# GpSimd's pause inside a group of gathers: for the landing of two groups instead of for TensorE's sum of all four

## Chip, cores and metric

The kernel runs on one core of a Trainium2 chip. The metric is the device time of one execution in microseconds (us); lower is better. Everything is float32 apart from some one-hot tables in bfloat16.

## What is computed

A graph layer is followed by a mixture of experts, each with a residual, over N = 6250 nodes of 256 features and E = 206250 edges, which come sorted by their target `dst`. The stage that the change touches computes the middle of the graph layer:

```
hh = (x @ W).reshape(n, 8, 32)
s_src, s_dst = einsum(hh, a_src), einsum(hh, a_dst)
scores = leaky_relu(s_src[src] + s_dst[dst], 0.2)
e = exp(scores - segment_max(scores, dst)[dst])
alpha = e / segment_sum(e, dst)[dst]
out = segment_sum(hh[src] * alpha[:, :, None], dst)
```

After it come a residual, a layer norm, an ELU, and a mixture of 16 experts of which each node uses the two that its router picks.

## The kernel before

A first stage writes a table in HBM with one row of 272 floats (1088 bytes) for each node: its 256 projected features and 16 scores. The edge loop (stage 3, from L1251 on) then walks over 49 tiles of 128 target nodes. A tile owns a window of 34 chunks of 128 edges, in four groups of 9, 9, 8 and 8 chunks (`GROUPS`; NG is 4). In the text they are the first to the fourth group; the code numbers them g = 0 to 3.

For each chunk **GpSimd (POOL)** issues one indirect DMA, a *gather*, at L1265: it fetches the 128 table rows of the chunk's source nodes into the buffer `gat`, which has one place for each of the 34 chunks. The DMA adds 16 to the group's semaphore `landed[g]` once it has landed. GpSimd runs one tile ahead: while the other engines work on tile t-1, it gathers for tile t. Its order is a plain loop over the groups and their chunks. Before a group's first gather it waits for the group's indices (`idx_ready`, L1257) and for VectorE to have read the same group of the tile before out of `gat` (`msg_ready`, L1259). In the middle of every group, before gather number GROUPS[g] // 2 counting from 0 (the fifth), it waits once more, for TensorE's sum of the same group of the tile before (`sum_done`, L1262). Tile 0 is gathered by an earlier stage, at L882, so the loop gathers for 48 tiles: 1632 gathers. Tiles 1, 2 and 48 are unrolled, 3 to 47 are a hardware loop.

The other engines, for each group of each tile:

- **TensorE (PE)** looks up the target scores (L1349), and later multiplies the one-hot table with the messages and adds up in PSUM (L1363, the sum, whose end raises `sum_done`).
- **VectorE (DVE)** adds up the looked-up scores (L1395), waits for the whole group to have landed, adds source and target scores (L1399, the tile `both`: its first use of the gathered rows), takes the leaky ReLU (L1401), builds the one-hot table (L1407) and multiplies the gathered features with the weights (L1410, which raises `msg_ready`). Between the groups it closes the tile before (L1562 on).
- **ScalarE (ACT)** computes the exponentials (L1322, L1323) and turns the next tile's source numbers into indices (L1289, which raises `idx_ready`).
- **SyncE (SP)** writes 16 short lists for a finished tile (L1753), then fetches the next tile's targets, spread to all partitions, 1088 KB (`dst_row`, L1243), and the next edge numbers (L1235).

After the loop the experts' stage has two more indirect DMAs that the prediction uses: GpSimd gathers node rows (`xt`, L2010) and scatters results (`chosen`, L2019), and each scatter first waits until the one before has landed.

Of the kernel before, what the change touches and what calls it, by code (L numbers as in the profile page):

```python
# [44 lines left out]
GROUPS = (9, 9, 8, 8)  # L45
GSTART = (0, 9, 18, 26)
GMAX = max(GROUPS)
NG = len(GROUPS)
# [1119 lines left out]
def stage3(nc, opening, table, src_pad, dst_pad, dst_half, finish, node_iota, node_id, neg_main, dst_split, lo_i):  # L1168


    with ExitStack() as ctx:
# [26 lines left out]
        idx_ready, landed, rel_ready = opening.idx_ready, opening.landed, opening.rel_ready  # L1198
# [10 lines left out]
        sum_done, added = finish.sum_done, finish.added  # L1209
# [3 lines left out]
        def over_tiles(eng, body, link=None):  # L1213

            for t in range(DEPTH):
                body(t, t == 0, t)
            with eng.Fori(DEPTH, FULL) as it:
                if link:
                    link.loop(it, DEPTH, LINKS)
                body(it, False, DEPTH)  # L1220
            if link:
                link.end(FULL - DEPTH)
            body(FULL, False, DEPTH, True)

        @block.sync
        def _(sp):
            def window(t):
                return sp.value_load(lo_i[0:1, bass.ds(t, 1)], min_val=0, max_val=E)

            def edges(t):  # L1230
                lo = window(t)
                sp.wait_ge(cast_ready, t)
                sp.sem_inc(sp_turn, 1)
                for i, v in enumerate((src_pad, dst_pad)):
                    sp.dma_start(edges_i[i * WCH:(i + 1) * WCH, :],  # L1235
                                 v[bass.ds(lo, WIN)].rearrange("(r e) -> r e", e=P)).then_inc(edges_in, 16)

            def tile(t, head, old, last=False):
                if not head:
                    lo = window(t)  # L1240
                    sp.wait_ge(hotT_ready, t)
                    sp.sem_inc(sp_turn, 1)
                    sp.dma_start(dst_row[:, :], dst_half[bass.ds(lo, WIN)].unsqueeze(0).to_broadcast([P, WIN])).then_inc(row_in, 16)  # L1243
                if not last:
                    edges(t + 1)
                if old >= 3:
                    finish.record(sp, t - 3, sp_turn)

            over_tiles(sp, tile)

        @block.gpsimd  # L1251
        def _(pool):
            def tile(t, head, old, last=False):
                if head:
                    return
                for g in range(NG):
                    pool.wait_ge(idx_ready, t * NG + g + 1)  # L1257
                    pool.sem_inc(pool_turn, 1)
                    pool.wait_ge(msg_ready, (t - 1) * NG + g + 1)  # L1259
                    pool.sem_inc(pool_turn, 1)  # L1260
                    for k in range(GROUPS[g]):
                        if k == GROUPS[g] // 2:  # L1262
                            pool.wait_ge(sum_done, (t - 1) * NG + g + 1)
                            pool.sem_inc(pool_turn, 1)
                        pool.indirect_dma_start(gat[:, GSTART[g] + k, :], None, table,  # L1265
                                                bass.IndirectOffsetOnAxis(ap=idx[g][:, k:k + 1], axis=0)).then_inc(landed[g], 16)

            over_tiles(pool, tile)
# [1089 lines left out]
```

## Time and profile before

| | |
|---|---|
| time, 3 runs | median 2845.56 us (2843.28 to 2847.86) |
| the profiled execution | 2845.55 us, of which the span is 2843.8 us |
| mean granted TensorE clock over the span | 0.816 of full speed |
| the edge loop's gathers | from 175.6 us to 2217.5 us of the span |
| busy over the span | TensorE 63%, VectorE 58%, ScalarE 41%, GpSimd 65% |

The span goes from the first to the last instruction. A share of busy time is a mean over stages with different limits; which engine sets the pace of the edge loop is read from a stretch of that loop alone. In a row of a timeline the first two numbers are start and duration in us, and the bracket at the end tells how long the engine sat idle just before and what ended this. "issue" there means that nothing the profile shows was waited for.

### The profile page before, as it was taken

To read this page: it belongs to the slowest core of one execution; us is meant where nothing else is said; L and a number is where in the kernel's file an instruction comes from. 1 tells how busy PE (TensorE), PEld (TensorE's weight loads), DVE (VectorE), ACT (ScalarE), POOL (GpSimd) and SP (SyncE) were. 2 spreads that over 40 slices of the span, in tenths; PEclk is the share of its full clock that TensorE was granted. 3 is DMA by queue.
4 is the path that set the end of the run, shared out by engine and by line. 5 is a ranking of instruction groups with operands and counts; after the bars stand their busy time and mean duration, and the time that the engine had idled before them with its cause. 6 is when DMAs were issued, how large, how long until landed. Compare 5 with 4: busy or idle time off the path is not lost. (4 is left out here: it accounts for less than half of the span.)

```text
span 2843.8 us, 43550 instructions
## 1 busy us (share of the span) xinstructions
PE 1796.6 (63%) x9190; PEld 1469.2 (52%) x9191; DVE 1659.6 (58%) x3940; ACT 1154.8 (41%) x2125; POOL 1843.6 (65%) x1944
## 2 busy tenths in 40 slices
PE   6446655655556656556556655656555369999974
PEld 4334444444444444444444444444444268889963
DVE  6646666666666666666666666666666333333356
ACT  3424434434434434434434444444444123334442
POOL 2267777777777777777777777777777235555510
PEclk9768787877878777887878778877878689999987
DMA  6444554554554554554554554554554473333353
GB/s 205 108 129 130 148 148 130 148 148 130 147 148 129 148 148 130 148 147 129 148 148 130 148 148 129 148 148 129 148 148 130 89 245 102 101 100 105 105 176 116
DMA packets 179757, 393.55 MB, mean 138 GB/s; under 512 B 52145, under 2 KB 100577, under 8 KB 173449
## 3 DMA queue, kind: packets, MB, share of 16 engines
q0 software_dynamic: 93984, 273.52, 34.6%
q1 hardware_dynamic: 69512, 105.33, 11.3%
q10 hardware_dynamic: 16224, 14.30, 2.0%
q8 instruction: 13, 0.21, 0.0%
q14 instruction: 24, 0.19, 0.0%
HBM read 356.52 MB, written 36.47 MB: 138 GB/s over the span
## 5 line engine op out<-in xcount | busy, mean ns | idle before, releaser
L1265 POOL DMA_INDIRECT gat<-table,idx x1632 | 1543.3, 946 | 507.5 <-issue 469.1
L1363 PE MATMUL ps_sum<-msg,hot 128*128 128x264 f32 x3332 | 1094.5, 499 | 810.6 <-DVE msg L1410 656.3
L1363 PEld LDWEIGHTS ps_sum<-msg,hot 128*128 128x128 f32 x3332 | 828.0, 254 | 1016.6 <-issue 825.8
L1410 DVE TENSOR_TENSOR msg<-gat,ps_weight 128x2304 f32<-128x2304 f32 x196 | 472.4, 2410 | 8.1 <-ACT ps_weight L1322 8.1
L1399 DVE TENSOR_TENSOR both<-gat,ps_own 128x144 f32<-128x144 f32 x196 | 58.0, 296 | 421.2 <-DMA gat<-table,idx 415.2
L1322 ACT ACTIVATE ps_weight<-score 128x72 f32<-128x72 f32 x196 | 45.1, 230 | 531.5 <-DVE score L1401 530.2
L1407 DVE TENSOR_TENSOR hot<-ps_own,rel 128x1152 f32<-128x1152 f32 x196 | 251.0, 1280 | 0.0
L2019 POOL DMA_INDIRECT chosen<-o_sb,put_at x105 | 114.4, 1090 | 156.6 <-DMA chosen<-o_sb,put_at 85.3
L2095 PE MATMUL ps_ht<-xT,w_t 128*128 128x128 f32 x1712 | 213.6, 278 | 3.2 <-DVE w_t L2128 2.7
L2095 PEld LDWEIGHTS ps_ht<-xT,w_t 128*128 128x128 f32 x1712 | 201.7, 194 | 8.0 <-DVE w_t L2128 4.5
L2104 PE MATMUL ps_o<-w_sb,hidT 128*128 x840 | 199.2, 380 | 0.0
L1277 ACT ACTIVATE hotT<-dst_row,neg_id 128x4352 bf16<-128x4352 int16 x48 | 187.7, 3910 | 4.7 <-PE ps_look L1349 4.7
L1279 ACT ACTIVATE hotT<-hotT 128x4352 bf16<-128x4352 bf16 x48 | 183.8, 3830 | 1.5
L2104 PEld LDWEIGHTS ps_o<-w_sb,hidT 128*128 128x128 f32 x840 | 152.0, 191 | 16.4
L2010 POOL DMA_INDIRECT xt<-y_rows,get_at x111 | 111.1, 1001 | 50.1 <-issue 26.2
L1562 DVE TENSOR_TENSOR num<-acc,ps_sum 128x264 f32<-128x264 f32 x49 | 21.0, 429 | 209.6 <-PE ps_sum L1363 209.6
L2058 ACT ACTIVATE hidT<-ps_ht,b1T 128x128 f32<-128x128 f32 x424 | 120.9, 368 | 43.8 <-issue 43.8
L2052 ACT ACTIVATE xT<-ps_x 128x256 f32<-128x256 f32 x108 | 41.4, 383 | 212.0 <-PE ps_x L2086 212.0
L2128 DVE COPY w_t<-w_sb 128x1024 f32 x108 | 75.8, 702 | 75.9 <-issue 64.2
L1395 DVE TENSOR_REDUCE ps_own<-ps_look 128x144 f32<-128x432 f32 x196 | 114.5, 584 | 2.0 <-PE ps_look L1349 2.0
L1685 ACT ACTIVATE std<-var 128x1 f32<-128x1 f32 x49 | 9.9, 203 | 219.7 <-DVE var L1577 219.7
L1693 ACT ACTIVATE z<-num,nmr,rstd 128x256 f32<-128x256 f32 x49 | 29.4, 600 | 165.6 <-DVE nmr L1582 165.6
(398 smaller groups left out, 2195.4 us busy)
## 6 DMA issues: line engine op xcount, KB each, us to landing
dst_row<-dst_half SPq DMA_DIRECT2D x49, 1088.0 KB
gat<-table,idx POOLq DMA_INDIRECT x1666
b_t<-in_L_ffn_b_dram ACTq DMA_DIRECT2D x107, 128.0 KB, 3.0
w_sb<-in_L_ffn_w_dram SPq DMA_DIRECT2D x6, 2048.0 KB, 16.4
listing<-list_f SPq DMA_DIRECT2D x736, 0.5 KB
back<-chosen SPq DMA_DIRECT2D x5, 1792.0 KB, 8.2
table<-rows SPq DMA_DIRECT2D x49, 128.0 KB, 1.7
y_rows<-y SPq DMA_DIRECT2D x49, 128.0 KB, 5.9
```

The source lines that it names most:

```text
L1265: pool.indirect_dma_start(gat[:, GSTART[g] + k, :], None, table, bass.IndirectOffsetOnAxis(ap=idx[g][:, k:k + 1], axis=0)).then_inc(landed ...
L1277: act.activation(hotT[:, :], dst_row[:, :], ACT.Abs, bias=neg_id[:, bass.ds(t, 1)]).then_inc(apart_ready, 1)
L1279: act.activation(hotT[:, :], hotT[:, :], ACT.Relu, bias=1.0, scale=-1.0).then_inc(hotT_ready, 1)
L1363: last = pe.matmul(ps_sum[:, 0:SUM], hot[:, m, k, :], msg[:, m, k, :], start=(g == 0 and k == 0), stop=(g == NG - 1 and k == n - 1))
L1395: dve.tensor_reduce(looked[:, 0:n, :], ps_look[m][:, 0:n * SPLIT * 2 * HEADS].rearrange("p (j c h) -> p j h c", c=SPLIT, h=2 * HEADS), AX. ...
L1407: dve.tensor_tensor(hot[:, m, 0:n, :], iota.unsqueeze(1).to_broadcast([P, n, P]), rel[:, j:j + n].unsqueeze(2).to_broadcast([P, n, P]), AL ...
L1410: dve.tensor_tensor(msg[:, m, 0:n, 0:D].rearrange("p j (h d) -> p j h d", d=HD), gat[:, j:j + n, 0:D].rearrange("p j (h d) -> p j h d", d=HD),
L2010: pool.indirect_dma_start(xt[:, s, :], None, y_rows, bass.IndirectOffsetOnAxis(ap=get_at[:, s:s + 1], axis=0)).then_inc(x_in[s], 16)
L2019: pool.indirect_dma_start(chosen, bass.IndirectOffsetOnAxis(ap=put_at[:, s:s + 1], axis=0), o_sb[:, o, :], None).then_inc(o_out, 16)
L2058: last = act.activation(hidT[:, s, j * P:(j + 1) * P], ps_ht[s][:, j * P:(j + 1) * P], ACT.Relu, bias=b1T[:, bass.ds(e, 1), j:j + 1].rearr ...
L2095: last = pe.matmul(ps_ht[o][:, j * P:(j + 1) * P], w1_t[:, o, a, j * P:(j + 1) * P], xT[:, o, a * P:(a + 1) * P], start=(a == 0), stop=(a ...
L2104: last = pe.matmul(ps_o[o][:, 0:D], hidT[:, o, j * P:(j + 1) * P], w2_sb[:, bass.ds(e, 1), j, :].rearrange("p a b -> p (a b)"), start=(j = ...
```

## The change

The pause in the middle of a group stays in the second and fourth groups alone (g = 1 and 3). What it waits for is no longer the sum of the tile before, but the landing of the gathers that GpSimd itself has issued for this group so far. The threshold counts them: t earlier tiles of 16 × GROUPS[g] each, and 16 for each of the four gathers of this tile's first half.

```diff
                     for k in range(GROUPS[g]):
-                        if k == GROUPS[g] // 2:
-                            pool.wait_ge(sum_done, (t - 1) * NG + g + 1)
+                        if g % 2 == 1 and k == GROUPS[g] // 2:
+                            pool.wait_ge(landed[g], t * (16 * GROUPS[g]) + 16 * (GROUPS[g] // 2))
                             pool.sem_inc(pool_turn, 1)
                         pool.indirect_dma_start(gat[:, GSTART[g] + k, :], None, table,
                                                 bass.IndirectOffsetOnAxis(ap=idx[g][:, k:k + 1], axis=0)).then_inc(landed[g], 16)
```

The instructions of the other engines stay as they are. On GpSimd, the second group in the body of the hardware loop stood as follows before; `spread_b` is the list's name for the semaphore that this stage uses as `msg_ready`, and a wait stands at the instruction that it holds back.

```order
L1257 REGISTER_ALU
L1259 REGISTER_ALU [waits idx_ready]
L1265 DMA gat<-table,idx1 128x272 [waits spread_b]
L1265 DMA gat<-table,idx1 128x272 x3
L1265 DMA gat<-table,idx1 128x272 [waits sum_done]
L1265 DMA gat<-table,idx1 128x272 x4
```

The second and third groups of the same body in the changed kernel:

```order
L1257 REGISTER_ALU
L1259 REGISTER_ALU [waits idx_ready]
L1265 DMA gat<-table,idx1 128x272 [waits spread_b]
L1265 DMA gat<-table,idx1 128x272 x3
L1263 ISA
L1265 DMA gat<-table,idx1 128x272 [waits landed1]
L1265 DMA gat<-table,idx1 128x272 x4
L1257 REGISTER_ALU
L1259 REGISTER_ALU [waits idx_ready]
L1265 DMA gat<-table,idx2 128x272 [waits spread_b]
L1265 DMA gat<-table,idx2 128x272 x7
```

The fifth gather of the second group now waits for `landed1`, with one more instruction for the threshold ahead of it (L1263), and the third group has no pause at all. The first group reads like the third, the fourth like the second. The number and order of the gathers are the same.

## Rows read from the trace of the kernel before

**Rows 1.** Busy time by engine and stretch: three tile periods, then the whole loop.
```profile
core 0: us, PE busy (x) PEld busy (x) DVE busy (x) ACT busy (x) POOL busy (x), PEclk, DMA share, GB/s
1000.00:1042.52 42.52, 26.48 (x117) 20.76 (x117) 26.99 (x61) 18.21 (x29) 32.15 (x34) 0.77 0.51 142
...
178.00:2217.00 2039.00, 1213.79 (x5653) 956.94 (x5653) 1303.49 (x2864) 872.24 (x1337) 1540.87 (x1630) 0.80 0.50 141
```

**Rows 2.** All instructions of line 1265: durations, and what ended GpSimd's idle time before them.
```profile
L1265 POOL DMA_INDIRECT gat<-table,idx x1632: 942/946/1079, 175.6 to 2216.6; - x182
its engine sat idle before it (us, times) until:
  issue: 469.1, 1540
  DVE msg L1410: 36.0, 90
  PE ps_sum L1363: 2.3, 2
```

**Rows 3.** GpSimd's timeline at the start of the loop.
```profile
175.65 0.94 POOL L1265 DMA_INDIRECT gat<-table,idx  x1 [8.92 <-DVE msg L1410]
...
179.40 0.95 POOL L1265 DMA_INDIRECT gat<-table,idx  x1 [0.30 <-issue]
182.39 0.94 POOL L1265 DMA_INDIRECT gat<-table,idx  x1 [2.04 <-PE ps_sum L1363]
183.64 0.95 POOL L1265 DMA_INDIRECT gat<-table,idx  x1 [0.30 <-issue]
184.89 0.95 POOL L1265 DMA_INDIRECT gat<-table,idx  x1 [0.30 <-issue]
```

**Rows 4.** TensorE's timeline there: the sum that the stall of rows 3 waited for.
```profile
174.91 6.66 PE L1363 MATMUL ps_sum<-msg,hot 128*128 128x264 f32 x18 [2.25 <-issue]
```

**Rows 5.** Gathers of line 1265 counted from the loop's start (columns as in rows 1).
```profile
175.00:1209.50 1034.50, 780.80 (x826) 0.79 0.50 141
175.00:1220.50 1045.50, 789.06 (x835) 0.79 0.50 141
175.00:1230.50 1055.50, 796.61 (x843) 0.79 0.50 141
```

**Rows 6.** GpSimd's timeline in the 25th tile period of the loop.
```profile
1207.68 0.95 POOL L1265 DMA_INDIRECT gat<-table,idx  x1 [0.30 <-issue]
...
1218.94 0.95 POOL L1265 DMA_INDIRECT gat<-table,idx  x1 [0.30 <-issue]
...
1228.96 0.95 POOL L1265 DMA_INDIRECT gat<-table,idx  x1 [0.30 <-issue]
...
1233.96 0.95 POOL L1265 DMA_INDIRECT gat<-table,idx  x1 [0.30 <-issue]
```

**Rows 7.** VectorE's timeline there: its first use of the first three groups.
```profile
1210.51 0.30 DVE L1399 TENSOR_TENSOR both<-gat,ps_own 128x144 f32<-128x144 f32 x1 [2.12 <-DMA gat<-table,idx]
...
1221.73 0.30 DVE L1399 TENSOR_TENSOR both<-gat,ps_own 128x144 f32<-128x144 f32 x1 [3.59 <-DMA gat<-table,idx]
...
1233.46 0.29 DVE L1399 TENSOR_TENSOR both<-gat,ps_own 128x128 f32<-128x128 f32 x1 [3.60 <-DMA gat<-table,idx]
```

**Rows 8.** GpSimd's timeline in the experts' stage.
```profile
2320.66 1.00 POOL L2019 DMA_INDIRECT chosen<-o_sb,put_at  x1 [3.87 <-DMA chosen<-o_sb,put_at]
2321.96 0.96 POOL L2010 DMA_INDIRECT xt<-y_rows,get_at  x1 [0.30 <-issue]
2324.23 1.30 POOL L2019 DMA_INDIRECT chosen<-o_sb,put_at  x1 [1.31 <-DMA chosen<-o_sb,put_at]
2325.84 0.96 POOL L2010 DMA_INDIRECT xt<-y_rows,get_at  x1 [0.30 <-issue]
2327.81 1.33 POOL L2019 DMA_INDIRECT chosen<-o_sb,put_at  x1 [1.01 <-DMA chosen<-o_sb,put_at]
```

**Rows 9.** From issue to landing: line 2019's scatters, then line 1107's two gathers before the loop.
```profile
DMA to landing us min/median/max: 2.4/2.9/6.1
...
DMA to landing us min/median/max: 2.8/3.4/3.9
```

**Rows 10.** The issue of `dst_row` by SyncE, and busy time during and after its transfer.
```profile
1224.58 0.38 SPq L1243 DMA_DIRECT2D dst_row<-dst_half  x1
...
1226.20:1233.40 7.20, 4.49 (x28) 3.70 (x28) 3.05 (x14) 1.11 (x3) 5.43 (x6) 1.00 0.80 291
1233.40:1240.20 6.80, 2.71 (x6) 2.19 (x7) 6.04 (x14) 6.07 (x5) 4.98 (x6) 0.58 0.42 115
```

## Prediction

> **What bounds the kernel now.** I read first which engine sets the pace of the edge loop, from the busy time of one tile's period. In 42.52 us TensorE works 26.5, VectorE 27.0, ScalarE 18.2 and GpSimd 32.2 us [rows 1]. GpSimd looks three quarters busy, but the view of line 1265 tells more: of its 1632 gathers 1540 follow the one before after a gap that waits for nothing, 469.1 / 1540 = 0.30 us each [rows 2]. A gather with its gap is 0.95 + 0.30 = 1.25 us, and 34 × 1.25 = 42.5 us is the whole period. The 90 gaps put down to VectorE are of the same kind: 36.0 us less the 8.92 us ahead of the loop's first gather [rows 3] leaves 27.1 / 89 = 0.30 us. So **GpSimd issues without a break, and the loop is as long as its issue**: the last gather starts at 2216.6, 2041 us after the first at 175.65 [rows 2, 3], which is 1631 × 1.25 = 2039 us and one stall of 2.04 us.
>
> The other engines wait for the gathers. VectorE's first use of a group starts when the last gather of it has landed [rows 7], and TensorE waits for VectorE. Nothing in the loop can make up for time that GpSimd loses.
>
> **What the change removes.** The wait for the sum stands in 4 groups of 48 tiles, 192 places. It held GpSimd once, in the first group of the first tile, 2.04 us where 0.30 is normal [rows 3]; rows 2 count two gaps that ended with TensorE, 2.3 us together, so the other is an ordinary one. The gain is 2.04 - 0.30 = 1.74 us. Everywhere else the sum had been done long before. The few sequencer instructions around the waits lie beside the running gather, since even the gap at a group's start, with two waits in it, is 0.30 us: nothing gained or lost there.
>
> **What it adds.** Two pauses in each of 48 tiles, 96 in all. At each GpSimd has issued four gathers and may not issue the fifth until the fourth has landed. Queued behind are the rest of the group and all later groups; VectorE waits for them, and TensorE for VectorE. The pause has three pieces.
>
> 1. *From the start of a gather to its landing.* The page gives no landing for line 1265, so I take it from its consumer. Counting the gathers [rows 5], 826 have started by 1209.5: 24 tiles of 34, and ten. The one at 1207.68 is thus the ninth, the last of the first group, and VectorE, which had waited 2.12 us, uses the group at 1210.51: 2.83 us later [rows 6, 7]. In the same way 835 by 1220.5 makes the gather at 1218.94 the last of the second group; VectorE follows at 1221.73, 2.79 us later. Mean **2.81 us**. A landing is not over with the row of its gather, which is 0.95 us long. The bounds: scatters in the experts' stage land 2.4 us after issue at the least and 2.9 at the median, the two gathers before the loop 2.8 and 3.9 [rows 9]. The highest is a gather that shares the engines with `dst_row`: the one at 1228.96, last of the third group (843 by 1230.5 is 24 × 34 + 27), is used at 1233.46, 4.50 us later [rows 5 to 7].
>
> 2. *From the event to the next gather's start.* When GpSimd does wait, its queue is empty, and starting again takes time. The sum ended at 174.91 + 6.66 = 181.57 [rows 4], the gather started at 182.39 [rows 3]: **0.82 us**.
>
> 3. *What the gather would have taken anyway*: the next start is 1.25 us later without a pause.
>
> A pause costs 2.81 + 0.82 - 1.25 = 2.38 us. A second price needs no such sum. In the experts' stage GpSimd waits for the landing of its own scatter before the next one, and two such scatters start 2324.23 - 2320.66 = 3.57 and 2327.81 - 2324.23 = 3.58 us apart, with another gather issued in between [rows 8]; less 1.25 that is 2.33 us. I take **2.35 us**, between the two. After the pause the gathers run on at 1.25 us: after the stall at 182.39 they start at 183.64 and 184.89 [rows 3].
>
> The Trainium skill, "DMA: Bandwidth & Descriptors", section "Anatomy of one DMA — SWDGE (gpsimd) path", fits a DMA issued by GpSimd with a fixed 2.0 us and the bytes over 436e3 per us. By that, an estimate from the page, a gather of 128 × 1088 bytes takes 2.32 us, and if this counts from the gather's start, a pause costs 1.89 us and the time would be about 3025 us. The trace's 2.81 us does not agree, and is used.
>
> **The sum.** 96 × 2.35 = 225.6 us added, 1.7 removed: +223.9. The profiled execution took 2845.55 us (its span 2843.8), the same as the median of the runs, 2845.56. So 2845.55 + 223.9 = **3069.5 us**, and a tile's period becomes 42.5 + 4.7 = 47.2 us.
>
> What hides no part of this: the stages behind the loop start when its last tile is done, and shift as a whole. What is late next: nothing, since TensorE's and VectorE's 27 us only get more idle time around them. A lower TensorE clock in the longer gaps costs nothing at that slack.
>
> **The rivals.**
>
> *Landing is quicker in the pause.* While GpSimd pauses only its four gathers are in flight. At the scatters' least 2.4 us a pause is 2.4 + 0.82 - 1.25 = 1.97 us, and the time 2845.55 + 189 - 1.7 = 3033 us. For it: scatters do land so early. Against it: the two gathers before the loop, with few transfers around, needed 2.8 us at the least [rows 9], no less than those within it. The same page of the Trainium skill, section "Latency and other measured facts", says that a lighter load on HBM makes a DMA's fixed cost smaller; by that the time would move towards this rival, and rows 9 do not show it. Chance 0.06.
>
> *The transfer of `dst_row` falls into the pause of the fourth group.* Then a landing takes 4.50 instead of 2.81 us, 1.7 us more in 48 pauses: 81 us more, 3151 us. For it: the transfer is issued once per tile, at 1224.58, the DMA share is 0.80 until 1233.4 and 0.42 after it [rows 10]. Against it: the fourth gather of the fourth group starts at 1233.96 already [rows 6] and moves 2.35 us further away by the pause in the second group, while `dst_row` follows SyncE's lists, which follow the end of the fourth group of the tile before, so it does not move with this pause. It decides from 4 us of drift on. Chance 0.05.
>
> *Not slower: the pause lets the DMA queue drain and the gathers after it run closer.* If the gap of 0.30 us were back-pressure from the queue, the 17 gathers for each pause could win 2.35 / 17 = 0.14 us each, and from a gap of 0.16 us on the pause is paid back; at a gap of 0.16 the time is 2843.8 us, and below it the kernel is faster. Against it: after the stall of 2.04 us the gap is 0.30 at once [rows 3], and so it is behind each pause of the experts' stage [rows 8]. Chance 0.02.
>
> *The pause does not hold.* If the threshold were reached when GpSimd arrives, only the gain of 1.7 us would remain: 2843.8 us. The threshold counts exactly the four gathers just issued on top of all earlier tiles, so it can't be reached before the fourth lands. Chance 0.02.
>
> **How the numbers follow.** A measurement of this kernel can tell a difference of about 0.2% (5.7 us) from no change. My forecast has 0.85, the quick landing 0.06, `dst_row` 0.05, the two without a loss 0.02 each. Slower: 0.85 + 0.06 + 0.05 = 0.96; within 0.2%: 0.03, as the two last cases centre there; faster 0.01. Prices of 2.04 to 2.67 us per pause, landings from 2.5 to 3.1 us, give 3040 to 3100 us; that holds the forecast and half of the first rival, and the 4.50 us of `dst_row` lies outside.
>
> **What would show it.** In the profile after: 96 gaps of some 2.65 us before line 1265, put down to a DMA of `gat`, 48 before the fifth gather of the second group and 48 of the fourth, and 0.30 us everywhere else; a period of 47.2 us; no gap that ends with TensorE's sum; the stages after the loop as long as before. The landing would be wrong if the gaps are equal but of another size; `dst_row` if the fourth group's gaps are longer than the second's; the bound itself if the gaps are there and the period is not longer by their sum.

## Result and profile after

The change makes the kernel slower: 3079.46 us in the median of 8 runs (3072.5 to 3083.26) against 2846.78 us (2842.4 to 2849.09). The ratio is 1.0815 with a 95% interval of 1.080 to 1.083, about 232 us. The forecast was 3069.5 us. Ratios leave out executions in a slower state of the chip; only the experiment with one gather in between had one.

The profiled execution took 3078.86 us, its span is 3077.1 us. The view of line 1265, which answers to [rows 2], shows most of it:

```profile
L1265 POOL DMA_INDIRECT gat<-table,idx x1632: 941/949/1197, 174.6 to 2447.1; - x182
its engine sat idle before it (us, times) until:
  issue: 467.9, 1535
  DMA gat<-table,idx: 255.6, 96
```

There are 96 gaps that end with the landing of a gather, 255.6 / 96 = 2.66 us each. The other 1535 are 467.9 / 1535 = 0.30 us, as before. No gap ends with TensorE's sum any more. SyncE's and GpSimd's timelines show `dst_row`'s issue, then the pause in the fourth group of one tile and the pause in the second group of the next:

```profile
1006.78 0.39 SPq L1243 DMA_DIRECT2D dst_row<-dst_half  x1
...
1017.62 0.95 POOL L1265 DMA_INDIRECT gat<-table,idx  x1 [0.30 <-issue]
1018.88 0.94 POOL L1265 DMA_INDIRECT gat<-table,idx  x1 [0.30 <-issue]
1022.48 0.95 POOL L1265 DMA_INDIRECT gat<-table,idx  x1 [2.66 <-DMA gat<-table,idx]
1023.73 0.97 POOL L1265 DMA_INDIRECT gat<-table,idx  x1 [0.30 <-issue]
...
1042.57 0.95 POOL L1265 DMA_INDIRECT gat<-table,idx  x1 [0.30 <-issue]
1046.15 1.03 POOL L1265 DMA_INDIRECT gat<-table,idx  x1 [2.63 <-DMA gat<-table,idx]
```

From the fourth gather's start to the fifth's it is 1022.48 - 1018.88 = 3.60 us, where 1.25 us is normal. Behind the pause the gap is 0.30 us again; nothing is caught up. The gather directly behind the second group's pause is longer than the others (1.03 us in the last row): of these 48 gathers 23 take over 1.0 us, their mean is 1.01 us, and in the kernel before none of the 48 takes over 0.95 us. Behind the fourth group's pause none does. The busy time by stretch (columns as in [rows 1]): one tile period, the loop, and the stages behind and ahead of the loop.

```profile
1000.00:1047.30 47.30, 28.79 (x119) 22.28 (x118) 27.00 (x60) 18.41 (x28) 32.35 (x34) 0.75 0.43 127
178.00:2450.00 2272.00, 1272.47 (x5660) 995.61 (x5658) 1302.41 (x2864) 877.15 (x1337) 1547.02 (x1630) 0.77 0.45 127
2448.00:3077.10 629.10, 497.59 (x3100) 446.98 (x3100) 244.94 (x683) 223.62 (x657) 243.54 (x238) 0.89 0.41 126
0.00:174.60 174.60, 80.07 (x423) 61.19 (x425) 107.99 (x391) 59.03 (x128) 57.66 (x75) 0.79 0.52 151
```

A period holds the same 34 gathers as [rows 1] and lasts 47.3 us in place of 42.5. VectorE's work in it is the same, 27.0 us. TensorE's grew from 26.5 to 28.8 us, at a granted clock of 0.75 after 0.77, and this costs nothing, since it waits longer for VectorE anyway: the waits view gives 902.0 us for its sum after 656.3 before.

```profile
PE ps_sum L1363 <- DVE msg L1410: 902.0, 169, 9.7
```

The whole difference adds up. The loop from its first gather's start to its last one's end took 2448.0 - 174.6 = 2273.4 us, before 2217.5 - 175.6 = 2041.9: 231.5 us more. The gaps account for 255.6 - 96 × 0.30 = 226.8, the stall for the sum that fell away for -1.7, and 1632 gathers of 950 instead of 946 ns for 6.5 (1549.8 us busy after 1543.3), half of it in the 48 gathers behind the second group's pause. Behind the loop 629.1 us after 626.3, ahead of it 174.6 after 175.6. Together 233.3 us, which is the difference of the two profiled executions.

### The profile page after: what moved, and what is told of

It reads as the page before. It is cut to its first block and busy times, and to the rows that moved or that the text cites. A ratio compares the mean times of both kernels' runs of the same rounds, so it can differ in the third digit from the quotient of the medians.

```text
span 3077.1 us, 43544 instructions
## 1 busy us (share of the span) xinstructions
PE 1853.5 (60%) x9190; PEld 1506.4 (49%) x9191; DVE 1658.7 (54%) x3940; ACT 1160.3 (38%) x2125; POOL 1851.0 (60%) x1944
## 5 line engine op out<-in xcount | busy, mean ns | idle before, releaser
L1265 POOL DMA_INDIRECT gat<-table,idx x1632 | 1549.8, 950 | 732.5 <-issue 467.9
L1363 PE MATMUL ps_sum<-msg,hot 128*128 128x264 f32 x3332 | 1148.8, 519 | 958.1 <-DVE msg L1410 902.0
L1363 PEld LDWEIGHTS ps_sum<-msg,hot 128*128 128x128 f32 x3332 | 865.9, 266 | 1180.5 <-issue 973.2
```

The costliest lines, as they stand in the source:

```text
L1363: last = pe.matmul(ps_sum[:, 0:SUM], hot[:, m, k, :], msg[:, m, k, :], start=(g == 0 and k == 0), stop=(g == NG - 1 and k == n - 1))
```

## Experiments

My theory: GpSimd's issue is the bound, so each pause costs its full length, which is landing plus restart less what would have been issued meanwhile. The rivals: a fixed price of every stop; a loss that comes from giving up the wait for the sum; and, in special places, `dst_row`. All are edits of the changed kernel. The kernel before had 2848.46 us in the runs beside the first four experiments, 2852.78 us beside the last four.

**No pause at all.**

```diff
-                        if g % 2 == 1 and k == GROUPS[g] // 2:
-                            pool.wait_ge(landed[g], t * (16 * GROUPS[g]) + 16 * (GROUPS[g] // 2))
-                            pool.sem_inc(pool_turn, 1)
```

> No pause in any group, neither for a landing nor for the sum. Theory (GpSimd's issue sets the pace, the sum had long been done): 2845.6 - 1.7 = 2844 us, the same as before within the measurement; no gap before line 1265 beyond 0.31 us but the one ahead of the loop. Rival (pausing for the sum held something back that now collides): slower than before by 10 us or more. The gathers' median duration tells whether the 949 ns of the change (946 before) belong to the pauses: 946 if so.

2847.67 us, ratio 1.0 (0.9986 to 1.0014). The view of the gathers' line, three lines higher up in this kernel, has no gap that ends with a DMA or the sum, and it tells the landing outright:

```profile
L1262 POOL DMA_INDIRECT gat<-table,idx x1632: 942/946/1083, 174.3 to 2214.0; - x182
...
  issue: 469.8, 1542
  DVE msg L1407: 36.0, 90
...
DMA to landing us min/median/max: 2.7/2.8/5.8
```

So the wait for the sum was worth nothing in either direction, and the whole loss lies in the two new pauses. The landing takes 2.8 us at the median, which [rows 5 to 7] had given indirectly as 2.81. The largest value is 5.8. These three values are of the fourth group's gathers alone, 384 of the 1632; this trace has no landings of the others.

**The pause in the second group alone.**

```diff
-                        if g % 2 == 1 and k == GROUPS[g] // 2:
+                        if g == 1 and k == GROUPS[g] // 2:
```

> The pause for the landing in the second group alone, 48 in place of 96. Theory: 48 x 2.36 = 113 us more than no pause, 2957 us. Rival (the loss comes from leaving the wait for the sum, or from a shift against dst_row): near before or near the change, not in the middle.

2964.44 us, ratio 1.0404 (1.0384 to 1.0424), 116 us more than before. Its 48 gaps take 126.8 us together, 2.64 each, so 126.8 - 48 × 0.30 = 112.4 us of loss. Half the pauses, half the loss: each counts fully. Longer gathers add 1549.4 - 1543.3 = 6.1 us, half of it again directly behind the pause.

```profile
  DMA gat<-table,idx: 126.8, 48
...
DMA to landing us min/median/max: 2.7/3.9/7.0
```

The landings in this trace are those of the third group, where `dst_row` is moved. Read gather by gather they are, at the median, 2.8, 6.3, 6.1, 5.5, 4.6, 3.9, 3.5 and 2.8 us from the first to the eighth gather of the group. In the tile behind 1000 us `dst_row` is issued at 1012.35, between the starts of the second gather (1011.76) and of the third (1013.01). A gather that starts near that issue is thus late by some 3.5 us, and the later ones by less and less.

**The pause in the third group alone.**

```diff
-                        if g % 2 == 1 and k == GROUPS[g] // 2:
+                        if g == 2 and k == GROUPS[g] // 2:
```

> The pause in the third group alone, 48 of them, where the transfer of dst_row runs: a pause lasts as long as the landing does. Theory: there the fourth gather lands some 4.5 to 5.1 us after its start, so a pause costs 4.1 to 4.7 us, 48 of them 195 to 225 us: 3040 to 3070 us, about as much as both pauses of the change. Rival (a fixed price of a stop, wherever it stands): 113 us, 2957 us.

3127.82 us, ratio 1.098 (1.096 to 1.100). The fixed price is refuted, and my own figure was too low as well: these 48 pauses cost more than the 96 of the change. First their sum, then GpSimd's and SyncE's timelines around one:

```profile
  DMA gat<-table,idx: 298.8, 48
...
1019.59 0.94 POOL L1265 DMA_INDIRECT gat<-table,idx  x1 [0.30 <-issue]
1026.84 0.94 POOL L1265 DMA_INDIRECT gat<-table,idx  x1 [6.32 <-DMA gat<-table,idx]
...
1020.02 0.39 SPq L1243 DMA_DIRECT2D dst_row<-dst_half  x1
```

A gap is 298.8 / 48 = 6.23 us. The fourth gather starts at 1019.59, SyncE issues `dst_row` 0.43 us later, and the fifth gather starts at 1026.84. Less the restart of 0.82 us the landing came at 1026.0, 6.4 us after its gather's start. `dst_row` itself lands 6.5 us after its issue at the median in this run. I had taken the 4.5 us of a gather later in that transfer [rows 6, 7]; one that starts just ahead of it waits for nearly all of it, as the landings of the run before show too.

**The pause in all four groups.**

```diff
-                        if g % 2 == 1 and k == GROUPS[g] // 2:
+                        if k == GROUPS[g] // 2:
```

> The pause in all four groups, 192. Theory: 144 x 2.36 + 48 x 4.0 (third group, under dst_row) = 532 us, 3376 us. Rival with a fixed price: 192 x 2.36 = 453 us, 3297 us. If VectorE or TensorE took over as the bound in between, less than either.

3370.31 us, ratio 1.1837 (1.1812 to 1.1863), 522 us more.

```profile
  DMA gat<-table,idx: 584.5, 192
```

The gaps cost 584.5 - 192 × 0.30 = 526.9 us, close to the theory's 532 and clear of the fixed price's 453. Its loop's gathers start from 174.1 to 2741.3 us, some 53 us per tile, and all 192 gaps are there. That the expected 4.0 us for the third group fits here and failed in the run before is a matter of where the awaited gather starts. The third group's gaps are 4.2 us here and not 6.2, as the pauses ahead have moved its gathers against `dst_row`: in the tile behind 1000 us `dst_row` is issued at 1002.40 and the awaited gather starts at 1006.59, 4.2 us later. The gather of [rows 6, 7] starts 1228.96 - 1224.58 = 4.4 us behind the issue and takes 4.50 us to be used.

**One gather, then two, between the awaited one and the wait.** The wait is for the last gather of the group before, and stands before the second, then (k == 2) the third gather of the second and third groups.

```diff
-                        if g % 2 == 1 and k == GROUPS[g] // 2:
-                            pool.wait_ge(landed[g], t * (16 * GROUPS[g]) + 16 * (GROUPS[g] // 2))
+                        if g in (1, 2) and k == 1:
+                            pool.wait_ge(landed[g - 1], (t + 1) * (16 * GROUPS[g - 1]))
```

> 96 pauses for a landing again, but before the second gather of the second and third groups, and for the last gather of the group before: one gather is issued in between. Theory (a pause is landing, 2.81 us after the start, plus 0.82 us restart, less what would have been issued meanwhile): the second gather normally starts 2.50 us after the awaited one, so 2.81 + 0.82 - 2.50 = 1.13 us per pause, 108 us in all, 2955 us. Rival 1 (each stop for a landing has a fixed price of 2.36 us): 227 us, 3074 us. Rival 2 (only the landing counts, starting again is free): 0.31 us each, 30 us, 2877 us.

The runs spread widely: 2980.4 and 2983.7 us at a mean granted clock of 0.81, 3021.7 at 0.72 and 3088.94 at 0.65. The ratio is 1.0523 (1.0439 to 1.0606). Even the profiled execution, 2980.4 us, lies 25 us above the theory's 2955. Its trace tells what to make of it:

```profile
  issue: 458.8, 1461
  DMA gat<-table,idx: 138.1, 96
...
652.48 0.95 POOL L1265 DMA_INDIRECT gat<-table,idx  x1 [0.30 <-issue]
654.72 0.94 POOL L1265 DMA_INDIRECT gat<-table,idx  x1 [1.30 <-DMA gat<-table,idx]
655.97 0.95 POOL L1265 DMA_INDIRECT gat<-table,idx  x1 [0.30 <-issue]
...
699.62 0.94 POOL L1265 DMA_INDIRECT gat<-table,idx  x1 [1.45 <-DMA gat<-table,idx]
702.37 0.94 POOL L1265 DMA_INDIRECT gat<-table,idx  x1 [1.81 <-issue]
```

The pause costs 138.1 / 96 - 0.30 = 1.14 us, where the theory said 1.13, the free restart 0.31 and the fixed price 2.36. So landing and restart are separate pieces, and the gather issued in between is won back. The remaining 16 us of the loop in this run lie mostly in nine gaps of 1.8 us like the one at 702.37, which stands one gather behind the wait and is put down to nothing; the next run shows this kind alone. Behind the loop this execution took 635.9 us after 626.3, which no pause explains.

> The same 96 waits, before the third gather: two gathers are issued in between. Theory: 2.81 + 0.82 = 3.63 us lies below the 3.75 us after which the third gather starts anyway, so the waits cost nothing: 2847 us, no gap over 0.35 us. Rival 1 (fixed price): 3074 us.

2872.39 us, ratio 1.0072 (1.0046 to 1.0098). The waits are indeed free at almost all places; only 3.6 us are put down to a DMA. But the time is 20 us over before, which no theory had:

```profile
  issue: 503.7, 1590
  DVE msg L1410: 20.5, 39
  DMA gat<-table,idx: 3.6, 2
...
673.16 0.95 POOL L1265 DMA_INDIRECT gat<-table,idx  x1 [0.30 <-issue]
676.58 0.94 POOL L1265 DMA_INDIRECT gat<-table,idx  x1 [2.46 <-issue]
677.82 0.95 POOL L1265 DMA_INDIRECT gat<-table,idx  x1 [0.30 <-issue]
```

1590 gaps of 0.30 us would be 484 us, and 20 us are over. They sit in nine gaps of 2.35 to 2.48 us right at the gather behind a wait, in each of the two groups at every eleventh tile, put down to nothing. The nine gaps of the run before stand ahead of the same nine gathers, counted from the loop's start, though no wait stands right there in that kernel. What they are stays open.

**The change once more, beside these.**

> The change once more, on the chip of the other experiments. Theory: 96 gaps of 2.66 us. If the 949 ns of a gather belong to the change, they are there again and the time is 1.0815 of before; if they belonged to that one execution, the median is 946 ns, and the time about 96 x 2.36 - 1.7 = 225 us over before, 1.079 of it.

3074.91 us, ratio 1.0782 (1.0748 to 1.0817); the profiled execution took 3071.41. The 96 gaps take 254.7 us, 2.65 each, and the median gather is 946 ns again, all of them together 1545.8 us:

```profile
L1265 POOL DMA_INDIRECT gat<-table,idx x1632: 940/946/1199, 173.6 to 2440.7; - x182
...
  DMA gat<-table,idx: 254.7, 96
```

So half of the 6.5 us, the 2 ns or so on every gather, belongs to the first profiled execution of the change. The other half comes with the pauses. Of the 48 gathers directly behind the second group's pause 20 take over 1.0 us here too, and their mean is 1.00 us, which is 2.7 us in all. The same place has some 25 such gathers each in the runs with the pause in the second group alone and in all four, and none in the kernel before, without pauses, or with the pause in the third group alone. The expectation took the median for the answer, and a median does not see 20 gathers of 1632. Why these gathers are longer was not examined.

**The pause in the third group, with half of `dst_row`.**

```diff
-                    sp.dma_start(dst_row[:, :], dst_half[bass.ds(lo, WIN)].unsqueeze(0).to_broadcast([P, WIN])).then_inc(row_in, 16)
+                    sp.dma_start(dst_row[:, 0:WIN // 2], dst_half[bass.ds(lo, WIN // 2)].unsqueeze(0).to_broadcast([P, WIN // 2])).then_inc(row_in, 16)
```

> As with the pause in the third group alone, but dst_row is fetched for half of the window only, 544 of 1088 KB (the other half keeps an earlier tile's targets, so the scores of its edges lack their target part). Theory (the pause of 6.2 us lasts until dst_row has been moved): the transfer takes half of its 6.7 us, the gap shrinks by about 1.8 to 3.3 us to 3 to 4.5 us, and the time to 2970 to 3045 us. Rival (it is the place among the other transfers, or the scores' order, and not dst_row): 3128 us again.

3061.19 us, ratio 1.0728 (1.0691 to 1.0765), above the range that I gave. The gap did shrink as the theory said, from 6.23 to 207.2 / 48 = 4.32 us:

```profile
  DMA gat<-table,idx: 207.2, 48
...
2408.10:3063.60 655.50, 519.20 (x3216) 461.83 (x3214) 249.71 (x700) 229.17 (x677) 261.81 (x246) 0.90 0.40 124
```

The second row is the stretch behind the loop: 655.5 us where the kernel before has 626.3. That stage does more work here (3216 matmuls after 3110). This kernel leaves out the target part of half of the scores, so presumably the router picks other experts. The 29.2 us there account for the excess: without them the profiled execution's 3065.32 us would be 3036, within the range. `dst_row` lands 3.8 us after its issue here, 2.7 less than in full, and the pause became 1.9 us shorter. Together with the landings in the second experiment this shows that the long pause in the third group is the wait behind `dst_row`'s transfer.

## Why the prediction was right, and where it was off

- **The bound.** The forecast rested on GpSimd issuing without a break. With 48, 96 and 192 pauses the loop grew by the sum of the gaps each time, to within the few us of the longer gathers, so this is shown.
- **What was removed.** The wait for the sum, priced at a gain of 1.7 us, made no measurable difference when it was taken away alone.
- **The price of a pause.** 2.35 us were forecast, 2.66 - 0.30 = 2.36 us measured. Its two pieces hold one by one: the landing is 2.8 us in the profile of the kernel without pauses, and the experiment with one gather in between gives 1.14 us where landing plus restart give 1.13. The second price, 2.33 us from two pairs of scatters, agreed by the choice of the pairs. In the kernel before 60 scatters waited for the one ahead, and their starts lie 3.21 to 6.13 us apart, 3.78 at the median, which less 1.25 would make 2.5. Their restart is 0.82 us as in the first piece. By the fit of "DMA: Bandwidth & Descriptors" in the Trainium skill, section "Anatomy of one DMA — SWDGE (gpsimd) path", the estimate was 2.32 us for a gather of this size, and 3025 us. The landings of 2.8 us and the 3079.46 us measured do not agree with it.
- **The sum.** 10 us too low against the first runs, within the range. The terms at fault are small: "the gathers run on at 1.25 us" missed 6.5 us, as they took 950 ns on average in that profiled execution, and about 3 us of it come back with the pause in the second group in every run that has one; "the stages after the loop as long as before" missed 2.8 us. Beside the other experiments, where the median gather took 946 ns, the profiled execution of the same kernel had 3071.4 us.
- **The gaps are not all equal.** The forecast wanted 2.65 us everywhere. Two of the 96 are longer, the fourth group's of the first and last tiles, at most 3.9 us, which costs 2 us in all.
- **Rivals.** A quicker landing in the pause did not come: it is 2.8 us without any pause, and the gaps need the same with them (3.60 us from start to start, less 0.82). So these runs do not show the smaller fixed cost at a lighter load of HBM that the Trainium skill's "DMA: Bandwidth & Descriptors" ("Latency and other measured facts") states. `dst_row` does not reach the fourth group's pause, as argued: the awaited gather starts 1018.88 - 1006.78 = 12.1 us behind its issue, and in that run it lands 6.7 us after issue at the median. But the mechanism is real and larger than I priced it: 6.4 us of landing, seen where the pause stands in the third group, so the 4.50 us that the prediction had as its highest bound were no bound. Behind a pause the gathers do not run closer.

## What to carry to other kernels

An engine that looks 75% busy can be the bound: if its idle time consists of the same short gap before every instruction, as here, it has no slack, and each wait that holds it costs its full length in every pass. Waiting for one's own last DMA costs landing plus restart less one issue (2.8 + 0.8 - 1.25 us here). With two more issues in between the same wait cost next to nothing here, apart from 20 us that stayed unexplained, so a wait for a landing belongs at least two issues behind the DMA that it waits for. Beside `dst_row`, with 6.4 us to the landing, two would not be enough by the same sum; that was not run. Before placing one, look at which large transfer runs at that point of the period: the same pause cost 2.4 us in one group and 5.9 us in another.

## What was not expected of the hardware

A gather of 136 KB that started 0.43 us ahead of the issue of a transfer of 1088 KB on another queue landed after 6.4 us instead of 2.8. With two gathers between the awaited one and the wait, nine gaps of 2.35 to 2.48 us, where 0.30 is usual, stand ahead of gathers whose wait had been met in time, every eleventh tile in the same group. In the kernel with one gather in between, gaps of 1.8 us stand ahead of the same nine gathers, the third of their group, although the wait is one gather earlier there. Neither the kernel before nor the one without pauses shows such gaps. No row names what ends them, and the cause was not settled. The gather directly behind a pause in the second group took 1.00 to 1.01 us on average where 0.95 is usual, while of those behind a pause in the first, third or fourth group none took over 1.0 us, apart from 6 of 48 in the run with half of `dst_row`; this too stays open.
